# Causal mask by a constant from TensorE and max(., 0) in the copy, weight rounding on VectorE, new instruction order

## Chip, cores and metric

One Trainium2 chip, one program on all 8 cores, each with 2 of the 16 sequences. The metric is the device time in microseconds of the slowest core, the median over runs. Engines in the rows: PE is TensorE's matmul, PEld its weight load, DVE VectorE, ACT ScalarE, POOL GpSimd, SP SyncE.

## What is computed

A causal linear attention with random features, then a selective state-space mixer, with a quantised feed-forward network (FP4 in blocks of 16) behind each. Per sequence 256 tokens of 128 channels. Shortened:

```
# attention: 16 heads of 8, 64 features a head
xn = layernorm(x);  q, k, v = split(xn @ w_qkv.T + b_qkv)
feat(z) = (z/|z| @ omega)**2 * exp(clip(root2s * z/|z| @ omega - s, -20, 20)) * scale
S[t, u] = feat(q)[t] . feat(k)[u]   for u <= t, else 0
x1 = x + (S v / max(sum_u S, 1e-6)) @ w_out.T + b_out
# ffn, twice with the same weights: once behind attention, once behind the mixer
g, u = q4(xn) @ q4(w_gate).T, q4(xn) @ q4(w_up).T;  out = q4(silu(g) * u) @ q4(w_down).T
# mixer: 256 inner channels, 16 states
u = silu(conv4(x));  dt = softplus(dt_proj(...));  h = exp(dt*A) * h + dt*u*B;  y = sum_n h*C + u*D
out = glu(gelu((y * silu(z)) @ w_out)) + skip
```

All features are positive, so every score is 0 or more, and a score that the mask sets to 0 is one for which the key is later than the query.

## The kernel before

The program is written engine by engine: one list of calls for each of TensorE, VectorE, ScalarE, GpSimd and SyncE, executed strictly in the order written, with semaphores between them. No scheduler changes anything; the lists are the order. In the calls the first number is the sequence (0 or 1) of the core, the second the head pair, the state or the tile.

Attention works in head pairs, 8 a sequence. For a pair, TensorE projects queries and keys on omega (`project`, L1641, two pairs at a time), ScalarE writes exp and square (`features_in`, L776, L778), GpSimd clips (L595), VectorE multiplies (`features`, L1207), TensorE makes the scores of both heads in two banks of PSUM (`scores`, L1657 and L1661: per head 256 columns of queries against the first 128 keys, and 128 against the last 128). The two blocks on the diagonal go through VectorE, which multiplies them by a triangle of ones (`mask`, L1217); when that is done ScalarE copies the block between (`cross`, L788), 128 queries against 128 earlier keys. `context` (L1684) multiplies by v. Pairs 0 to 11 use two pairs of banks in turn, pairs 12 to 15 (the last four of sequence 1) only one (`score_bank`). Then `context_by_token`, `attention_out` (the division), `transpose_att`, `project_out` and `add_attention` (L1240).

The feed-forward weights are rounded once: scales and quotient on VectorE (`round_weights`, L1118 to L1134), then add, subtract and multiply on GpSimd (`round_weights` there, L582 to L589), in halves of 560 columns; `ffn_weights` turns them on TensorE.

The mixer makes x_dbl (B, C and the input of dt) on TensorE, ScalarE copies it (`copy_xdbl`, L898), SyncE stores B and C in DRAM and loads each row of them to all partitions (L472, L477), in groups of 4 states. `softplus_in`, `softplus_log` (L926, Ln) and `make_dt` give dt. Then for each of 16 states: decay = exp(dt*A) on ScalarE (L940), drive = dt*u*B on VectorE (`make_drive`, L1365) or, for states 3, 6, 9, 12, 15, on GpSimd (L604), a scan on VectorE (L1379), its product with C on GpSimd (`read_out`, L616), and the sum over states on TensorE (`sum_states`, L1803). A scan waits for the read-out three states back, a read-out for the sum three states back. `make_y`, `mix_out` (L1810), `gelu`, `glu_in` follow.

## Time and profile before

| | us |
|---|---|
| median of 3 runs | 207.32 (207.12 to 207.49) |
| profiled execution | 206.94 |
| its span, slowest core (core 4) | 205.2 |
| spans of the 8 cores | 201.9 to 205.2 |

The trace is that of core 4. The span runs from the core's first instruction to its last; the profiled execution took 1.74 us more than it. A trace gives for each instruction its start and its duration; rows of one kind are merged, with their count behind an x.
### The profile page before, as it was taken

The page shows a single profiled execution, that of the slowest core. Times are in us where ns is not written, and L with a number is a line of the kernel's source. Part 1 is how long each engine was busy: PE and PEld are TensorE (multiplying, and loading weights), DVE is VectorE, ACT ScalarE, POOL GpSimd, SP SyncE. Part 2 cuts the span into 40 slices and gives each one's busy share as a digit, 9 for nine tenths or more (in the row PEclk, how much of TensorE's full clock was granted, in tenths as well). Part 3 has the DMA queues.
Part 4 walks back from the last instruction along what each step waited for, and adds up shares of the span by engine and source line. Part 5 has one row for each costly group of instructions (what it writes and reads, how often), then busy time and mean ns, then how long its engine had stood idle before and what let it go on. Part 6 is the DMA issues. An engine that isn't in the chain of part 4 may idle for free.

```text
span 205.2 us, 2252 instructions; the slowest of 8 cores (201.9 to 205.2 us)
## 1 busy us (share of the span) xinstructions
PE 150.4 (73%) x613; PEld 81.5 (40%) x613; DVE 155.9 (76%) x292; ACT 107.9 (53%) x233; POOL 97.5 (47%) x126
## 2 busy tenths in 40 slices
PE   5897685999968538689527998847973976855694
PEld 2342353565635326365412472312310532522374
DVE  6587588466986788665389989899999946678880
ACT  2145576449863224434987667983653622529321
POOL 3602945716670021400049998867998494020700
PEclk9999588569999955969655699996698599585858
DMA  5771000000000000000699500499400000000001
GB/s 115 161 149 40 0 2 3 0 2 2 3 0 0 3 0 0 0 2 6 95 143 355 228 2 6 74 141 406 198 2 0 0 0 0 0 0 3 0 0 51
DMA packets 7549, 11.23 MB, mean 55 GB/s; under 512 B 2281, under 2 KB 5362, under 8 KB 7538
## 3 DMA queue, kind: packets, MB, share of 16 engines
q1 hardware_dynamic: 6994, 10.84, 21.0%
q10 hardware_dynamic: 544, 0.26, 0.4%
q8 instruction: 5, 0.08, 0.2%
q14 instruction: 6, 0.05, 0.1%
HBM read 10.77 MB, written 0.33 MB: 54 GB/s over the span
## 4 chain that ended last, share of the span: by engine, by line
PE 17%; DVE 11%; POOL 7%; issue 6%; ACT 5%; DMA 5%; DVEq 0%; POOLq 0%
PE bank L1803 6%; POOL read L616 5%; DMA c_row<-b_and_c_rows 5%; DVE state L1379 2%; PE bank L1755 2%; PE bank L1810 2%; POOL drive L604 1%; PE bank L1728 1%; DVE tanh_z L1394 1%; PE bank L1737 1%; PE bank L1817 1%; ACT bank L940 1%; PE bank L1585 1%; DVE tanh_z L1389 1%; PE bank L1768 1%
## 5 line engine op out<-in xcount | busy, mean ns | idle before, releaser
L1803 PE MATMUL bank<-read,ident 128*128 128x512 f32 x64 | 39.8, 743 | 7.9 <-POOL read L616 7.6
L616 POOL TENSOR_TENSOR read<-state,c_row 128x512 f32<-128x512 f32 x32 | 40.7, 1290 | 8.9 <-DVE state L1379 4.8
L1379 DVE TENSOR_TENSOR_SCAN state<-bank,drive 128x512 f32<-128x512 f32 x32 | 37.7, 1209 | 4.2 <-POOL drive L604 2.9
L940 ACT ACTIVATE bank<-conv,neg_a 128x255 f32<-128x255 f32 x64 | 27.8, 468 | 17.3 <-DVE state L1379 17.2
L1803 PEld LDWEIGHTS bank<-read,ident 128*128 128x128 f32 x64 | 13.3, 231 | 30.1 <-POOL read L616 21.6
L1217 DVE TENSOR_TENSOR s_sb<-bank,causal 128x512 f32<-128x512 f32 x16 | 11.0, 689 | 9.4 <-PE bank L1661 8.9
L595 POOL TENSOR_SCALAR expf<-expf 128x512 f32<-128x512 f32 x16 | 10.7, 666 | 15.3 <-ACT expf L776 14.8
L1657 PE MATMUL bank<-sqf 64*128 64x256 f32 x64 | 13.6, 507 | 4.7 <-ACT s_sb L788 2.5
L1207 DVE SCALAR_TENSOR_TENSOR sqf<-expf,scale_f,sqf 128x512 f32<-128x512 f32 x16 | 14.5, 932 | 2.7 <-POOL expf L595 2.7
L776 ACT ACTIVATE expf<-bank,minus_s,root2s 128x512 f32<-128x512 f32 x16 | 12.5, 780 | 5.6 <-PE bank L1641 5.6
L1365 DVE TENSOR_TENSOR drive<-bank,b_row 128x512 f32<-128x512 f32 x22 | 14.3, 672 | 0.7 <-DVE state L1379 0.5
L1641 PE MATMUL bank<-znt,omega 32*128 32x512 f32 x32 | 11.2, 777 | 3.7 <-ACT sqf L778 3.3
L1755 PE MATMUL bank<-wdown,ffn_ht 128*128 128x128 f32 (+1 forms) x48 | 11.7, 423 | 2.4 <-ACT ffn_ht L844 2.4
L604 POOL TENSOR_TENSOR drive<-half_x,b_row 128x512 f32<-128x512 f32 x10 | 12.7, 1272 | 0.7 <-DVE state L1379 0.7
L526 POOL TENSOR_SCALAR b_ln_rstd<-b_ln_mv 128x2 f32<-128x2 f32 x2 | 0.4, 191 | 24.8 <-DVE b_ln_mv L1157 24.8
L1755 PEld LDWEIGHTS bank<-wdown,ffn_ht 128*128 128x128 f32 (+1 forms) x48 | 10.3, 317 | 3.7 <-ACT ffn_ht L844 3.7
L1591 PE MATMUL bank<-ident 128*128 128x512 f32 x16 | 9.4, 719 | 2.4 <-POOL causal L504 2.4
L1657 PEld LDWEIGHTS bank<-sqf 64*128 64x128 f32 x64 | 6.1, 227 | 12.2 <-issue 7.6
L788 ACT ACTIVATE s_sb<-bank 128x256 f32<-128x256 f32 x16 | 6.2, 386 | 8.2 <-PE bank L1661 4.7
L1744 PE MATMUL bank<-ident,ffn_h 128*128 128x128 f32 (+1 forms) x24 | 5.8, 366 | 6.2 <-DVE ffn_h L1314 4.2
L778 ACT ACTIVATE sqf<-bank 128x512 f32<-128x512 f32 x16 | 9.6, 599 | 0.0
L1768 PE MATMUL bank<-xnt_b,wtap 128*128 128x256 f32 (+3 forms) x32 | 9.0, 445 | 0.7 <-ACT xnt_b L868 0.7
(191 smaller groups left out, 291.6 us busy)
## 6 DMA issues: line engine op xcount, KB each, us to landing
b_row<-b_and_c_rows SPq DMA_DIRECT2D x8, 512.0 KB, 11.0
c_row<-b_and_c_rows SPq DMA_DIRECT2D x8, 512.0 KB, 11.1
wtap<-conv_w_t_dram SPq DMA_DIRECT2D x1, 512.0 KB
xa<-x_dram ACTq DMA_DIRECT2D x2, 128.0 KB, 3.0
out_dram<-x SPq DMA_DIRECT2D x2, 128.0 KB, 1.9
wqkv<-w_qkv_t_dram SPq DMA_DIRECT2D x1, 192.0 KB
b_row<-w_down_dram SPq DMA_DIRECT2D x1, 176.0 KB, 4.0
omega<-omega_t_dram SPq DMA_DIRECT2D x1, 128.0 KB, 3.3
```

The source lines that it names most:

```text
L604: pool.tensor_tensor(drive[:, m % DRIVES], dtu_sb[:, b], b_row[:, s].unsqueeze(1).broadcast_to([P, DT, SEQ]), ALU.mult).then_inc(pool_driv ...
L616: pool.tensor_tensor(read[:, m % READ_BUFFERS], state[:, m % STATE_BUFFERS], c_row[:, s].unsqueeze(1).broadcast_to([P, DT, SEQ]), ALU.mult ...
L776: act.activation(expf[:, n % SLOT_BUFFERS], bank[:, PROJ_BANKS[n % 2]], ACT.Exp, bias=minus_s[:], scale=root2s[:]).then_inc(exp_done.sem, 1)
L940: last = act.activation(decay(m)[:, c, 1:], dt[:, b, c, 1:], ACT.Exp, scale=neg_a[:, c, s:s + 1])
L1207: dve.scalar_tensor_tensor(feat[:, n % SLOT_BUFFERS], expf[:, n % SLOT_BUFFERS], scale_f[:], sqf[:, n % SLOT_BUFFERS], ALU.mult, ALU.mult) ...
L1365: dve.tensor_tensor(drive[:, m % DRIVES], dtu(b), b_row[:, s].unsqueeze(1).broadcast_to([P, DT, SEQ]), ALU.mult).then_inc(drive_done, 1)
L1379: dve.tensor_tensor_scan(state[:, m % STATE_BUFFERS].rearrange("p c t -> p (c t)"), bank[:, FIRST_BANK[b] + m % DECAYS], drive[:, m % DRIV ...
L1641: pe.matmul(bank[:, PROJ_BANKS[j % 2]], omega[rows_of(j), j // 2 % 2], znt[rows_of(j), b], start=True, stop=True).then_inc(proj_ps.sem, 1)
L1657: pe.matmul(bank[:, score_bank(n) + h, 0:SEQ], f[:, SEQ:SEQ + P], f[:, 0:SEQ], start=True, stop=True)
L1755: last = pe.matmul(bank[:, f.down_bank, t * C:(t + 1) * C], f.ht[0:size, t, k], wdown[0:size, k], start=(k == 0), stop=(k == 2))
L1768: last = pe.matmul(bank[:, FIRST_BANK[b] + 2 + c, delay:SEQ], wtap[:, TAPS - 1 - delay, c * P:(c + 1) * P], xnt_b[:, b, 0:SEQ - delay], st ...
L1803: pe.matmul(bank[:, FIRST_BANK[b] + 3], ident[:], read[:, m % READ_BUFFERS].rearrange("p c t -> p (c t)"), start=(s == 0), stop=(s == STAT ...
```

## The change

1. A constant `beyond` (bf16, 128 x 384) holds -2^127 wherever the key is later than the query in the two diagonal blocks and 0 elsewhere. Ahead of each pair's scores TensorE multiplies it by the identity (`ident_16`) into both banks, and the score matmuls add to it. The copy out of PSUM is then max(., 0) over all 384 columns of both heads at once: ScalarE's Relu for 12 pairs, VectorE's for pairs 2, 6, 10 and 14. `mask` and `cross` are gone, and with them the wait of one for the other.
2. The new matmuls wait for the free bank only; the wait for the features stands behind them.
3. The six steps of weight rounding move from GpSimd to VectorE (`round_half`).
4. The constants take one memset and two selections more on GpSimd; what waits for them waits for 11 instead of 8.
5. A dummy Exp near the end (`load_exp_table`) is left out; before, it loaded the table of Exp between two Silu.
6. The lists of all engines are in a new order.

```diff
-BUILT = 8 + 3 + 2 + 1
+MASKS = 11
+BUILT = MASKS + 3 + 2 + 1
+BEYOND = -2.0 ** 127
+VECTOR_COPIES = (2, 6, 10, 14)
...
+                for first in (0, SEQ):
+                    block = beyond[:, first:first + P]
+                    pool.affine_select(out=block, in_=block, compare_op=ALU.is_ge, fill=BEYOND,
+                                       base=0, pattern=[[1, P]], channel_multiplier=-1
+                                       ).then_inc(built, 1)
...
-            def cross(b, j):
+            def copy_scores(b, j):
                 n = PAIRS * b + j
                 act.wait_ge(s_ps.sem, n + 1)
-                act.wait_ge(s_diag_done.sem, n + 1)
                 if n >= S_BUFFERS:
                     act.wait_ge(ctx_ps.sem, n + 1 - S_BUFFERS)
-                act.activation(s_sb[:, n % S_BUFFERS, :, P:SEQ],
-                               bank[:, score_bank(n):score_bank(n) + 2, P:SEQ],
-                               ACT.Copy).then_inc(s_cross_done.sem, 1)
+                act.activation(s_sb[:, n % S_BUFFERS],
+                               bank[:, score_bank(n):score_bank(n) + 2, 0:SEQ + P],
+                               ACT.Relu).then_inc(s_done, 1)
...
-            def mask(b, j):
+            def copy_scores(b, j):
                 n = PAIRS * b + j
                 dve.wait_ge(s_ps.sem, n + 1)
                 if n >= S_BUFFERS:
                     dve.wait_ge(ctx_ps.sem, n + 1 - S_BUFFERS)
-                dve.tensor_tensor(
-                    s_sb[:, n % S_BUFFERS].rearrange("p h (k t) -> p h k t", t=P)[:, :, 0:3:2],
-                    bank[:, score_bank(n):score_bank(n) + 2, 0:SEQ + P].rearrange(
-                        "p h (k t) -> p h k t", t=P)[:, :, 0:3:2],
-                    causal[:].unsqueeze(1).unsqueeze(1).broadcast_to([P, 2, TILES, P]), ALU.mult
-                ).then_inc(s_diag_done.sem, 1)
+                dve.tensor_scalar(s_sb[:, n % S_BUFFERS],
+                                  bank[:, score_bank(n):score_bank(n) + 2, 0:SEQ + P], 0.0, None,
+                                  ALU.max).then_inc(s_done_dve, 1)
...
                     pe.wait_ge(v_done.sem, v_done.at(n, TILES))
-                pe.wait_ge(feat_done.sem, n + 1)
                 out = pairs_out(n)
                 if out:
-                    pe.wait_ge(s_diag_done.sem, out)
-                    pe.wait_ge(s_cross_done.sem, out)
+                    wait_scores_out(out)
+                for h in range(2):
+                    pe.matmul(bank[:, score_bank(n) + h, 0:SEQ + P], ident_16[:], beyond[:],
+                              start=True, stop=False)
+                pe.wait_ge(feat_done.sem, n + 1)
                 for h in range(2):
                     f = feat[PH * h:PH * (h + 1), n % SLOT_BUFFERS]
                     pe.matmul(bank[:, score_bank(n) + h, 0:SEQ], f[:, SEQ:SEQ + P], f[:, 0:SEQ],
-                              start=True, stop=True)
+                              start=False, stop=False)
...
             keep_busy()
             keep_busy()
+            keep_busy()
+            spread_bias()
             transpose_xn(0)
-            spread_bias()
-            transpose_xn(1)
             qkv(0)
```

The first place is TensorE's last rounds of scores. Before, from the scores of its pair 5 (L1657, L1661) to the first network's gates (L1728); L1684 is context, L1585 the transposition of the network's input.

```order
L1657 MATMUL bank<-sqf 128x256 x2
L1661 MATMUL bank<-sqf 128x128 x2
L1684 MATMUL bank<-s_sb,vext 32x256 x4
L1684 MATMUL bank<-s_sb,vext 32x128 x4
L1657 MATMUL bank<-sqf 128x256 x2
L1661 MATMUL bank<-sqf 128x128 x2
L1684 MATMUL bank<-s_sb,vext 32x256 x4
L1684 MATMUL bank<-s_sb,vext 32x128 x4
L1657 MATMUL bank<-sqf 128x256 x2
L1661 MATMUL bank<-sqf 128x128 x2
L1585 MATMUL bank<-ident,ffn0_xq 128x128 x2
L1728 MATMUL bank<-wgate,ffn0_xqt 128x352 x2
```

Now, from the scores of the same pair 5 to the last scores; L1649 is the mask constant, L1654 and L1658 are scores, L1580 is the transposition, L1723 are gates, L1732 ups.

```order
L1649 MATMUL bank<-beyond_the_query,ident_16 128x384 x2
L1654 MATMUL bank<-sqf 128x256 x2
L1658 MATMUL bank<-sqf 128x128 x2
L1580 MATMUL bank<-ident,ffn0_xq 128x128 x2
L1723 MATMUL bank<-wgate,ffn0_xqt 128x352
L1649 MATMUL bank<-beyond_the_query,ident_16 128x384 x2
L1654 MATMUL bank<-sqf 128x256 x2
L1658 MATMUL bank<-sqf 128x128 x2
L1723 MATMUL bank<-wgate,ffn0_xqt 128x352
L1732 MATMUL bank<-wup,ffn0_xqt 128x352
L1649 MATMUL bank<-beyond_the_query,ident_16 128x384 x2
L1654 MATMUL bank<-sqf 128x256 x2
```

Each round of scores has two matmuls more in front, and the transposition, gates and ups of sequence 0 now stand between the last three rounds, where they stood behind the last.

The second place is VectorE's seam between the two sequences' scans. Before, from the second sequence's first `make_u` (L1330); L1379 is a scan, L1365 a drive, L1335 silu(z), L1343 and L1347 are `make_dt`.

```order
L1330 SCALAR_TENSOR_TENSOR u<-tanh_x,half_x 128x256
L1365 TENSOR_TENSOR drive<-bank,b_row 128x512
L1379 SCALAR_TENSOR_TENSOR state<-bank,drive 128x512
L1365 TENSOR_TENSOR drive<-bank,b_row 128x512
L1330 SCALAR_TENSOR_TENSOR u<-tanh_x,half_x 128x256
L1379 SCALAR_TENSOR_TENSOR state<-bank,drive 128x512 x2
L1365 TENSOR_TENSOR drive<-bank,b_row 128x512 x2
L1335 SCALAR_TENSOR_TENSOR silu_z<-tanh_z,bank 128x512
L1354 MEMSET bank 128x4
L1379 SCALAR_TENSOR_TENSOR state<-bank,drive 128x512 x2
L1343 TENSOR_TENSOR conv<-half_x,tanh_x 128x512
L1347 TENSOR_TENSOR half_x<-conv,u 128x512
```

Now (L1323 is `make_u`, L1372 a scan, L1358 a drive, L1328 silu(z), L1336 and L1340 `make_dt`):

```order
L1358 TENSOR_TENSOR drive<-bank,b_row 128x512
L1323 SCALAR_TENSOR_TENSOR u<-tanh_x,half_x 128x256
L1372 SCALAR_TENSOR_TENSOR state<-bank,drive 128x512
L1323 SCALAR_TENSOR_TENSOR u<-tanh_x,half_x 128x256
L1372 SCALAR_TENSOR_TENSOR state<-bank,drive 128x512
L1358 TENSOR_TENSOR drive<-bank,b_row 128x512
L1328 SCALAR_TENSOR_TENSOR silu_z<-tanh_z,bank 128x512
L1372 SCALAR_TENSOR_TENSOR state<-bank,drive 128x512 x2
L1347 MEMSET bank 128x4
L1336 TENSOR_TENSOR conv<-half_x,tanh_x 128x512
L1340 TENSOR_TENSOR half_x<-conv,u 128x512
L1358 TENSOR_TENSOR drive<-bank,b_row 128x512 x3
```

Both `make_u` stand two scans and a drive further back, all 16 scans stand ahead of `make_dt`, and three drives stand ahead of the second sequence's first scan. Before, scan 15 and one drive stood between `make_dt` and that scan.

The third place is TensorE near the end of the scans, from the long row of state sums (L1803, now L1798) to the last one; L1810 (now L1805) is `mix_out`, L1817 (L1812) `glu_in`. Before:

```order
L1803 MATMUL bank<-read,ident 128x512 x16
L1810 MATMUL bank<-tanh_z,wmix 128x256 x2
L1803 MATMUL bank<-read,ident 128x512 x3
L1817 MATMUL bank<-mix_t,wglu 128x256 x2
L1803 MATMUL bank<-read,ident 128x512 x2
L1585 MATMUL bank<-ident,mix_t 128x128 x2
L1803 MATMUL bank<-read,ident 128x512 x2
```

Now:

```order
L1798 MATMUL bank<-read,ident 128x512 x17
L1805 MATMUL bank<-tanh_z,wmix 128x256 x2
L1798 MATMUL bank<-read,ident 128x512
L1812 MATMUL bank<-mix_t,wglu 128x256 x2
L1798 MATMUL bank<-read,ident 128x512 x2
L1580 MATMUL bank<-ident,mix_t 128x128 x2
L1798 MATMUL bank<-read,ident 128x512 x2
```

`mix_out` of sequence 0 stands two state sums later, and `glu_in` one. On VectorE `make_y(0)` stands behind scan 12 of sequence 1 instead of in front of scan 11, and on GpSimd the last drive stands in front of read-out 13 instead of behind it. On ScalarE the copy of dt*u stands in front of the first decay of each sequence instead of behind it. The exponential of A's logarithm, which waits for the last weights, stands behind the second sequence's transposed q and k instead of in front of the first's.

## Rows read from the trace of the kernel before

**Rows 1.** The page's busy time, share of the span and instructions by engine.
```profile
PE 150.4 (73%) x613; PEld 81.5 (40%) x613; DVE 155.9 (76%) x292; ACT 107.9 (53%) x233; POOL 97.5 (47%) x126
```

**Rows 2.** Busy time by stage; columns: stretch, engines, PEclk, DMA share, GB/s.
```profile
18.50:66.00 47.50, 39.08 (x299) 23.24 (x300) 33.99 (x62) 29.23 (x59) 26.00 (x32) 0.82 0.00 1
66.00:106.00 40.00, 26.19 (x110) 17.61 (x108) 26.76 (x72) 19.58 (x45) 5.08 (x15) 0.75 0.17 24
106.00:139.40 33.40, 25.65 (x62) 11.24 (x62) 31.45 (x35) 24.88 (x55) 28.11 (x26) 0.84 0.55 143
139.40:169.80 30.40, 22.23 (x40) 8.71 (x40) 26.13 (x31) 14.14 (x31) 26.00 (x21) 0.78 0.23 92
169.80:205.20 35.40, 22.55 (x70) 14.34 (x68) 23.79 (x60) 13.84 (x30) 7.02 (x13) 0.71 0.03 8
```

**Rows 3.** The same view, one stretch inside the attention.
```profile
36.00:46.00 10.00, 10.00 (x57) 6.02 (x59) 5.18 (x7) 4.44 (x10) 4.29 (x5) 0.56 0.00 1
```

**Rows 4.** Groups by form, 18.5 to 66 us; columns as in the page's section 5.
```profile
L1217 DVE TENSOR_TENSOR s_sb<-bank,causal 128x512 f32<-128x512 f32 x16 | 11.0, 689 | 9.4 <-PE bank L1661 8.9 <-PE bank L1684 0.4
...
L778 ACT ACTIVATE sqf<-bank 128x512 f32<-128x512 f32 x16 | 9.6, 599 | 0.0
...
L788 ACT ACTIVATE s_sb<-bank 128x256 f32<-128x256 f32 x16 | 6.2, 386 | 8.2 <-PE bank L1661 4.7 <-DVE s_sb L1217 3.1 <-issue 0.3
...
L582 POOL TENSOR_TENSOR b_row<-b_row,c_row 128x560 f32<-128x560 f32 x2 | 2.7, 1362 | 8.9 <-DVE c_row L1134 8.8
```

**Rows 5.** The same view, 0 to 100 us.
```profile
L1128 DVE TENSOR_TENSOR b_row<-b_row,wscale 128x1120 f32<-128x1120 f32 x1 | 1.3, 1315 | 0.0
```

**Rows 6.** Waits, 18.5 to 66 and then 139.4 to 169.8 us; columns: who, total, times, longest.
```profile
PE bank L1641 <- ACT sqf L778: 3.3, 2, 2.7
ACT s_sb L788 <- DVE s_sb L1217: 3.1, 5, 1.0
...
DVE state L1379 <- POOL drive L604: 2.9, 1, 2.9
```

**Rows 7.** TensorE in order of time; columns: start, us, engine, line, operation, [idle before].
```profile
2.41 3.78 PE L1591 MATMUL bank<-ident 128*128 128x512 f32 x4 [2.41 <-POOL causal L504]
...
9.65 1.53 PE L1603 MATMUL bank<-wqkv,att_t 128*128 128x384 f32 x4
...
16.59 0.62 PE L1610 MATMUL bank<-ident,qk 128*128 128x128 f32 x4
...
18.48 1.13 PE L1641 MATMUL bank<-znt,omega 32*128 32x512 f32 x4 [0.41 <-ACT znt L765]
...
66.86 0.86 PE L1684 MATMUL bank<-s_sb,vext 128*32 128x256 f32 x16
```

**Rows 8.** VectorE in order of time, same columns.
```profile
56.29 0.41 DVE L1240 TENSOR_TENSOR x<-bank,xab 128x256 f32<-128x256 f32 x1
...
68.62 0.52 DVE L1296 TENSOR_TENSOR ffn_h<-ffn_h,bank 128x352 f32<-128x352 f32 x1 [0.63 <-PE bank L1737]
...
106.01 1.22 DVE L1379 TENSOR_TENSOR_SCAN state<-bank,drive 128x512 f32<-128x512 f32 x1
...
137.87 1.22 DVE L1379 TENSOR_TENSOR_SCAN state<-bank,drive 128x512 f32<-128x512 f32 x1
...
142.08 3.44 DVE L1379 TENSOR_TENSOR_SCAN state<-bank,drive 128x512 f32<-128x512 f32 x3
```

**Rows 9.** GpSimd in order of time, second sequence's read-outs 11 and 12.
```profile
160.32 1.27 POOL L616 TENSOR_TENSOR read<-state,c_row 128x512 f32<-128x512 f32 x1 [1.76 <-DVE state L1379]
163.11 1.26 POOL L616 TENSOR_TENSOR read<-state,c_row 128x512 f32<-128x512 f32 x1 [1.52 <-PE bank L1803]
```

**Rows 10.** ScalarE in order of time: copy of x_dbl, and Ln.
```profile
95.52 0.38 ACT L898 ACTIVATE xdbl<-bank 40x256 f32<-40x256 f32 x1 [1.18 <-PE bank L1786]
...
101.08 0.63 ACT L926 ACTIVATE half_x<-half_x 128x512 f32<-128x512 f32 x1
```

**Rows 11.** The chain that ended last; columns: start, us, what.
```profile
129.08 9.46 DMA c_row<-b_and_c_rows
```

More of the change, by code:

```diff
@@ L1135, in round_weights, with round_half @@
                                       ).then_inc(derived, 1)
+            def round_half(n, part):
+                half = (6 * P + HID) // 2
+                cols = slice(half * part, half * (part + 1))
+                wq, wr = wnat[:, cols], wround[:, cols]
+                if n == 0:
+                    dve.wait_ge(derived, DERIVED)
+                    dve.tensor_tensor(wq, wq, wr, ALU.add).then_inc(rounded[part], 1)
+                elif n == 1:
+                    dve.wait_ge(rounded[part], 1)
+                    dve.tensor_tensor(wq, wq, wr, ALU.subtract).then_inc(rounded[part], 1)
+                elif n == 2:
+                    dve.wait_ge(rounded[part], 2)
+                    scales = wscale[:, half // FP4_BLOCK * part:half // FP4_BLOCK * (part + 1), 0]
+                    dve.tensor_tensor(blocks(wq), blocks(wq), across(scales, half // FP4_BLOCK),
+                                       ALU.mult).then_inc(rounded[part], 1)
             def scale_weights():
@@ L1573, in _, with wait_scores_out @@
         def _(pe):
+            def wait_scores_out(n):
+                by_vector = sum(m in VECTOR_COPIES for m in range(n))
+                if n > by_vector:
+                    pe.wait_ge(s_done, n - by_vector)
+                if by_vector:
+                    pe.wait_ge(s_done_dve, by_vector)
             def spread_bias():
-                pe.wait_ge(built, 8)
+                pe.wait_ge(built, MASKS)
                 pe.wait_ge(qkv_loaded, 16 * QKV_LOADS)
@@ L1835, in _ @@
             keep_busy()
+            transpose_xn(1)
+            keep_busy()
             qkv(1)
[L1837 to L1838 removed]
             transpose_zn(0)
@@ L1846, in _ @@
             scores(0, 2)
+            scores(0, 3)
+            project(0, 3)
             context(0, 0)
-            project(0, 3)
-            scores(0, 3)
             transpose_zn(1)
+            context(0, 1)
             scores(0, 4)
@@ L1853, in _ @@
             scores(0, 5)
-            context(0, 1)
-            ffn_weights(0)
             scores(0, 6)
@@ L1858, in _ @@
             project(1, 1)
-            ffn_weights(1)
+            ffn_weights(0)
             context(0, 2)
             context(0, 3)
+            ffn_weights(1)
             scores(1, 0)
+            ffn_weights(2)
+            context_by_token(0)
+            scores(1, 1)
+            transpose_att(0)
             project(1, 2)
-            scores(1, 1)
-            context_by_token(0)
+            project_out(0)
             scores(1, 2)
-            ffn_weights(2)
+            context(1, 0)
+            scores(1, 3)
+            scores(1, 4)
             project(1, 3)
-            transpose_att(0)
-            scores(1, 3)
-            project_out(0)
-            scores(1, 4)
-            context(1, 0)
+            context(1, 1)
             scores(1, 5)
-            context(1, 1)
-            scores(1, 6)
-            context(1, 2)
-            scores(1, 7)
             transpose_xq(0, 0)
             gates(0, 0, 0)
+            scores(1, 6)
             gates(0, 0, 1)
+            ups(0, 0, 0)
+            scores(1, 7)
+            ups(0, 0, 1)
+            context(1, 2)
             context(1, 3)
-            ups(0, 0, 0)
-            ups(0, 0, 1)
             context_by_token(1)
@@ L1893, in _ @@
             gates(1, 0, 0)
-            gates(1, 0, 1)
             ups(1, 0, 0)
```

282 lines of the change are left out of this document (123 added, 159 removed).

## The prediction

> **What bounds the kernel now.** I read the page's first lines, then the busy times by stage, then waits and costs inside the first stage, then the moments at which the stages hand over. No engine is full over the span: VectorE 155.9 us and TensorE 150.4 us of 205.2 [rows 1]. So each stage has to be read alone [rows 2]. From 18.5 to 66 us (attention, 47.5 us) TensorE is busy 39.08, VectorE 33.99, ScalarE 29.23 and GpSimd 26.00: TensorE is nearest to full, and its granted clock is 0.82. From 36 to 46 us it is busy 10.00 of 10.00 at 0.56 [rows 3]: there TensorE is the limit, and it is one because it runs mostly at 1.2 GHz. From 66 to 106 us nothing is full: chains of small dependent steps set the end. From 106 to 139.4 us (scans of the first sequence) VectorE is busy 31.45 of 33.4. From 139.4 to 169.8 us (scans of the second) VectorE has 26.13 and GpSimd 26.00 of 30.4; GpSimd's is a chain of 21 instructions, 16 read-outs and 5 drives, of 1.24 us each. After that comes the tail, 35.4 us.
>
> The time is therefore what these five stages add up to, and I take the change stage by stage. I call S the start of the first scan (106.01 in [rows 8]).
>
> **Opening, to the first projection (18.48, [rows 7]).** GpSimd builds one more constant and makes two more selections ahead of the first matmul; TensorE starts at 2.41 behind eight such instructions, so 0.3 us each gives +0.6. Then come three warming matmul groups and the bias in front of the first transpose, where there were two. The first two took 3.78 together [rows 7]; a third costs between half of one of these (0.94) and all of it (1.9); I take 0.94, since it is the last. Moving the bias ahead hides the later transpose. The first projection of queries and keys, 9.65 before, comes at about 10.6. VectorE's long clearing is behind the first statistics now; that makes the normalised input late by some 2 us, but it is awaited only behind these matmuls. Then the chain is as before, plus the second sequence's normalisation (0.6) that now stands in it on VectorE, minus 0.6 that ScalarE spends today waiting for the exponential of A's logarithm with the transposed q and k ready (transposes end at 17.21, first projection 18.48, a copy of 0.6 between, [rows 7]). Net **+1.0**, bounds 0 and +2.
>
> **Attention.** What goes: 16 maskings on VectorE of 0.689 = 11.0 us, 16 copies on ScalarE of 0.386 = 6.2, and six rounding steps on GpSimd, at least 1.36 each [rows 4]. What comes:
> - ScalarE copies 12 pairs of 768 elements. The rows for 256 and 512 elements are 0.386 and 0.599 [rows 4], so 0.213 per 256, and 0.81 for 768: 9.7 us, net +3.5 on an engine with 18 us to spare. It loses its wait for the masking, 3.1 us [rows 6].
> - VectorE copies 4 pairs. Nothing in the trace is a copy of PSUM of this size. Two rows bound it: the 512-element masking, 0.689, and its extension at one element a cycle (1120 elements took 1.315 [rows 5], so 1.03 ns each): 0.69+0.26 = 0.95. I take 0.95, since the source is the same memory. 3.8 us.
> - Six rounding steps of 560 on VectorE: half of 1.315 and a fixed part, 0.66 to 0.75 each; 4.3 us. Net on VectorE -11.0+3.8+4.3 = -2.9. GpSimd's long tensor steps no longer run beside the features; a gain from that I count at nothing, since no row separates it.
> - TensorE gets 32 matmuls of 384 bf16 columns. No row shows a bf16 matmul. A 384-column f32 matmul leaves four records in 1.53 for two matmuls, 0.38 each; a 128-column one takes 0.155 (0.62 for four) [rows 7]. So one costs 0.155 to 0.38, 5.0 to 12.2 us in all. I take 0.19, half an f32 record, since a column is half the bytes: 6.1 us. They stand ahead of the wait for the features, so they fall partly into the 8.4 us in which TensorE idles in this stage.
>
> The last two points decide the stage. With f the share at 1.2 GHz, 0.82 = 1-f/2 gives f = 0.36; 14 of the 39.1 busy us ran at half speed. At 2.4 GHz throughout, the stage would hold 32 us of work, with the new matmuls 38. At today's clock it would hold 39.1+6.1/0.82 = 46.5 of 47.5. The row shows what went before the drop: between 28 and 36 us TensorE waited again and again, 3.3 us in all for squares alone [rows 6]. Features no longer queue behind the second sequence's root of norms, and the new matmuls fill a part of such waits, so I expect the stretch at 0.56 to run mostly at 2.4 GHz: its 10 us hold 10 x 0.56 = 5.6 us of work, -4.4. Half of the new matmuls of the first ten pairs are not hidden, 10 x 0.19 = +1.9. The wait for the masking goes, -3.1. With the +1.0 this puts the first sequence's attention sum, 56.29 today [rows 8], at **51.7**.
>
> The Trainium skill, TensorE: Matmul & The Clock Gate, "Part 1: The HAM clock gate", says that the slow state is the default and that activity lifts it. By that rule the new matmuls in front of waits would be worth something of their own; the trace agrees so far as its 0.56 follows a stretch with waits. The same page's "Back-to-back issue gap" gives a bf16 matmul N/2.4 + 2.5 ns. By that the new ones would take 0.16 each, an estimate of 5.2 us in all in place of 6.1; no row here can show it.
>
> **From there to S.** Most of the 4.6 is given back. The last four pairs have one pair of banks: copy (0.81 or 0.95), two new matmuls (0.38), scores, and so on in a ring, where masking, copy and scores stood (0.69+0.39). That is +0.1 a round, and the input transposition and gates of the first sequence now lie inside. I put the last context matmuls at 66.8, where they are (66.86 [rows 7]). What is left comes from VectorE's order: the first hidden scaling starts at about 64.7 instead of 68.62 [rows 8], both end before the second context is ready, so the second sequence's division comes 1.7 earlier and the first rounding needs no longer stand behind the addition. I carry 2.0 to the small matrix x_dbl, whose copy is at 95.52 [rows 10], so its rows leave 2.0 earlier too. Behind Ln (101.08 [rows 10]) today 4.3 us pass from its end to S, for a table, a decay, a copy and a drive beside dt; new are the same steps, the copy ahead of the table and the decay last, for which I take as long. S moves by **-1.9**, to 104.1; bounds -4.5 (all arrives) and +1.
>
> **Scans.** Between S and the second sequence's first scan lie 31.86 us (137.87 [rows 8]). Now the 16 scans, 1.15 each in a row of three [rows 8], and eight drives are followed by dt, Ln stands later by two scans, and the second table load no longer overlaps dt, about 31.3; but drives 1 and 2 lie before it. The rows of C for it left at 129.08 and took 9.46 [rows 11]; they leave at S+23.1 now as then, so GpSimd starts at S+32.6 instead of 33.4: -0.8. Its 21 instructions need 26.0 us and took 30.4 [rows 2]. The idle 4.4 has two big parts: 1.76 for a scan behind the first sequence's y, and 1.52 for the state sums, which TensorE held back behind the mixer's output matmul [rows 9]. Both now come later, where the drive fills the gap; the last drive stands ahead of read-out 13, so the last scan does not wait 2.9 us for it [rows 6]. I leave 2.0 of the 4.4: -2.4. Together **-3.2**, bounds 0 and -5.
>
> **Tail.** The extra Exp and two table loads are gone from ScalarE, but VectorE and TensorE end the chain: 0 to -1, I take **-0.1**.
>
> Sum: -1.9-3.2-0.1 = -5.2. The profiled execution took 206.94 (span 205.2 and 1.74 around it), so 201.7; the median is 0.4 above it: **202.1**.
>
> **Rivals.**
> - The clock does not rise. Then the new matmuls cost 12 in a full stage and the masking's removal only offsets it: S stays at 106, the scans give 3.2: 204.2. For it: every later stage has a mean of 0.71 to 0.84 [rows 2]. 0.16.
> - The attention gain arrives whole, S at -4.5: 199.5. For it: stage two holds idle time everywhere. Against: the ring. 0.11.
> - The reordering of scans does nothing, since VectorE is full there: only -1.9, 205.4. 0.09.
> - Slower: the second sequence's u stands behind two more scans and a drive (2.9 us). If this reaches x_dbl, the rows of C leave 2.9 later, GpSimd's chain starts 2.1 later than today instead of 0.8 earlier, and with the idle time unchanged the end is -1.9+2.1+1.0 of a read-out missed = +1.2: 208.5. It decides from where x_dbl's copy lies later than S+23.5. 0.13.
> - Gains and losses meet, within 0.2% of the median (about what a measurement tells from no change): 0.07.
>
> My forecast has the rest, 0.44, with 200.4 to 203.8 as its own range. Faster by over 0.2%: 0.44+0.16+0.11+0.09 = 0.80. For the range I reach from the second rival's side, 199.0, to 206.6, leaving out the slower case and most of the equal one.
>
> **What would show it.** Granted clock near 1 between 34 and 46 us; matmul records of 0.16 to 0.2; VectorE copies near 0.95; attention sum near 51.7, last context near 67.6, S near 104.1; GpSimd idle of some 2 us in the second scans. Wrong: TensorE busy at half clock through 30 to 50 us, or x_dbl of the second sequence later than S+23.5.

## The result, and the profile after

The changed kernel takes 210.2 us (median of 6 runs, 209.29 to 213.77) against 207.41 for the kernel before beside it: ratio 1.0144, 95% interval 1.0107 to 1.0181. It is slower by 2.8 us, where 5.2 less were forecast. (Ratios leave disturbed executions out, with only two left of e2, e3, e9 and e12, while the medians of times and the profiles of e2, e3 and e9 hold them, so a ratio is the number to compare.) The profiled execution took 210.39; its span is 208.6 on core 1, 3.4 more than before.

The spans of the cores are the first thing to read: core, span, mean granted TensorE clock.
```profile
core 1: 208.6 us, clock 0.815
...
core 5: 199.3 us, clock 0.863
```
Seven cores have 205.3 to 208.6 us. Core 5, with the same program, is 6 to 9 us shorter, near the forecast. What it does otherwise is the key to this case. The stages of the slowest core, cut at the same events as [rows 2] (first scan, start and end of GpSimd's second chain; columns as there), and the stretch of [rows 3]:
```profile
18.50:66.00 47.50, 44.34 (x335) 23.83 (x339) 36.95 (x69) 35.05 (x62) 16.43 (x24) 0.93 0.01 2
66.00:102.60 36.60, 23.54 (x118) 16.48 (x106) 24.72 (x65) 18.38 (x41) 8.47 (x20) 0.70 0.18 28
102.60:142.20 39.60, 29.78 (x62) 12.77 (x62) 33.49 (x35) 24.64 (x54) 26.39 (x21) 0.76 0.54 157
142.20:173.90 31.70, 22.56 (x39) 8.28 (x40) 27.01 (x29) 15.15 (x33) 25.87 (x21) 0.79 0.10 39
173.90:208.60 34.70, 20.48 (x70) 12.99 (x68) 23.55 (x60) 11.07 (x27) 6.46 (x12) 0.78 0.03 8
...
36.00:46.00 10.00, 10.00 (x101) 5.50 (x101) 7.72 (x9) 7.98 (x14) 4.65 (x7) 1.00 0.00 2
```
Attention went as forecast: granted clock 0.93 (0.82 before), 1.00 between 36 and 46 us (0.56), and the hand-over to the next stage comes earlier. The third stage is where the time goes: 39.60 us, 33.40 before. The new operations, as groups by form of 18.5 to 66 us, answer to [rows 4]:
```profile
L772 ACT ACTIVATE s_sb<-bank 128x768 f32<-128x768 f32 x12 | 9.7, 810 | 3.7 <-PE bank L1658 3.6
L1649 PE MATMUL bank<-beyond_the_query,ident 128*128 128x384 bf16 x32 | 8.6, 353 | 0.0
...
L1213 DVE TENSOR_SCALAR s_sb<-bank 128x768 f32<-128x768 f32 x4 | 3.8, 956 | 2.1 <-PE bank L1658 2.1
```
A record of 0.353 us is not the cost of a mask matmul, because such records overlap. In order of time, at a clock of 1.00:
```profile
46.27 0.49 PE L1649 MATMUL bank<-beyond_the_query,ident 128*128 128x384 bf16 x2
46.68 0.70 PE L1654 MATMUL bank<-sqf 64*128 64x256 f32 x4
```
Two records of 0.33 us end after 0.49, so the second starts 0.16 behind the first, and the scores start 0.41 behind it: 0.16 to 0.2 each.

VectorE in order of time answers to [rows 8]: the attention sum, the first scan, the seam between the sequences with the two halves of u, dt's two products and the second sequence's first scans, and the product behind y.
```profile
51.83 0.42 DVE L1233 TENSOR_TENSOR x<-bank,xab 128x256 f32<-128x256 f32 x1 [1.01 <-PE bank L1707]
...
102.59 2.34 DVE L1372 TENSOR_TENSOR_SCAN state<-bank,drive 128x512 f32<-128x512 f32 x2 [0.23 <-ACT bank L924]
...
121.05 3.04 DVE L1323 SCALAR_TENSOR_TENSOR u<-tanh_x,half_x 128x256 f32<-128x256 f32 x1
...
125.15 0.39 DVE L1323 SCALAR_TENSOR_TENSOR u<-tanh_x,half_x 128x256 f32<-128x256 f32 x1
...
134.92 1.46 DVE L1336 TENSOR_TENSOR conv<-half_x,tanh_x 128x512 f32<-128x512 f32 x1 [3.38 <-ACT half_x L910]
136.41 1.64 DVE L1340 TENSOR_TENSOR half_x<-conv,u 128x512 f32<-128x512 f32 x1
...
140.90 3.45 DVE L1372 TENSOR_TENSOR_SCAN state<-bank,drive 128x512 f32<-128x512 f32 x3 [0.30 <-ACT bank L924]
...
161.54 3.29 DVE L1387 TENSOR_TENSOR tanh_z<-tanh_z,silu_z 128x512 f32<-128x512 f32 x1
```
S is 102.59, 3.4 earlier than before. Then the seam: the two halves of u are the same instruction on the same shape and take 3.04 and 0.39 us. The second sequence's first scan is at S+38.3, before it was at S+31.86; the seam below is this time. The sum is: S -3.42, the seam +6.45, from there to the end +0.37 (67.33 before, 67.70 now), together +3.4.

Why 3.04? GpSimd on the same core, in order of time:
```profile
120.11 1.26 POOL L600 TENSOR_TENSOR drive<-half_x,b_row 128x512 f32<-128x512 f32 x1
121.34 2.47 POOL L612 TENSOR_TENSOR read<-state,c_row 128x512 f32<-128x512 f32 x2
...
158.12 4.94 POOL L612 TENSOR_TENSOR read<-state,c_row 128x512 f32<-128x512 f32 x4
163.01 1.26 POOL L600 TENSOR_TENSOR drive<-half_x,b_row 128x512 f32<-128x512 f32 x1
```
GpSimd works without a gap until 123.81; u ends at 124.09, that is 0.28 later. The product behind y starts at 161.54 and ends at 164.83; GpSimd's five instructions there, without a gap, end at 164.27. Drives and scans, which read one operand from PSUM, keep 0.67 and 1.2 us beside the same GpSimd work. The kernel before has the same spread in smaller size. VectorE, then GpSimd, on core 4:
```profile
121.78 0.40 DVE L1330 SCALAR_TENSOR_TENSOR u<-tanh_x,half_x 128x256 f32<-128x256 f32 x1
...
124.60 1.50 DVE L1330 SCALAR_TENSOR_TENSOR u<-tanh_x,half_x 128x256 f32<-128x256 f32 x1
...
134.43 1.64 DVE L1347 TENSOR_TENSOR half_x<-conv,u 128x512 f32<-128x512 f32 x1
...
157.43 1.68 DVE L1394 TENSOR_TENSOR tanh_z<-tanh_z,silu_z 128x512 f32<-128x512 f32 x1
```
```profile
123.32 3.90 POOL L616 TENSOR_TENSOR read<-state,c_row 128x512 f32<-128x512 f32 x3
```
There the u of 1.50 ends at 126.10, while GpSimd's row of three read-outs runs on without a gap to 127.22. So u can also be let in between two GpSimd instructions, before the row ends. Core 5 of the changed kernel, VectorE and then GpSimd, shows that too:
```profile
core 5 of [0, 1, 2, 3, 4, 5, 6, 7], span 199.3 us
...
120.05 0.58 DVE L1323 SCALAR_TENSOR_TENSOR u<-tanh_x,half_x 128x256 f32<-128x256 f32 x1
...
121.69 0.39 DVE L1323 SCALAR_TENSOR_TENSOR u<-tanh_x,half_x 128x256 f32<-128x256 f32 x1
```
```profile
119.08 1.28 POOL L600 TENSOR_TENSOR drive<-half_x,b_row 128x512 f32<-128x512 f32 x1
120.31 2.91 POOL L612 TENSOR_TENSOR read<-state,c_row 128x512 f32<-128x512 f32 x2
```
Its second sequence's first scan is at 133.95 with S at 101.29: S+32.66. On the seven others u took 3.02 to 3.05 and the scan stands at S+37.9 to S+38.8.

The rest of the 5.7 us between these cores comes behind the first 2.46. TensorE on core 1, in order of time:
```profile
119.80 1.88 PE L1798 MATMUL bank<-read,ident 128*128 128x512 f32 x4
124.15 0.62 PE L1781 MATMUL bank<-u,wx 128*40 128x256 f32 x2 [2.48 <-DVE u L1323]
125.60 1.07 PE L1781 MATMUL bank<-u,wx 128*40 128x256 f32 x2 [0.82 <-DVE u L1323]
126.60 2.08 PE L1798 MATMUL bank<-read,ident 128*128 128x512 f32 x2
128.61 2.07 PE L1788 MATMUL bank<-xdbl,wdt 8*128 8x256 f32 x4
```
and on core 5:
```profile
118.80 1.88 PE L1798 MATMUL bank<-read,ident 128*128 128x512 f32 x4
120.69 0.63 PE L1781 MATMUL bank<-u,wx 128*40 128x256 f32 x2
122.14 0.63 PE L1781 MATMUL bank<-u,wx 128*40 128x256 f32 x2 [0.82 <-DVE u L1323]
122.70 1.12 PE L1798 MATMUL bank<-read,ident 128*128 128x512 f32 x2
123.75 1.12 PE L1788 MATMUL bank<-xdbl,wdt 8*128 8x256 f32 x4
```
x_dbl now stands in front of the state sums on TensorE, so its wait for u (2.48 + 0.82) is everyone's. Behind it the granted clock falls: the dt matmuls take 2.07 (1.12 on core 5), a sum 2.08 (1.12); the clock of 120 to 130 us is 0.74 on core 1 and 1.00 on core 5. From u's start to dt's first product go 13.87 us here and 9.07 there: 2.46 is u itself, 2.3 the rest of this way, in which the clock is low. Then dt's products, late, meet GpSimd's last read-outs, which are late too: 1.46 + 1.64 for 1.25 + 0.69, +1.2 with the gaps.

The Trainium skill, SBUF — State Buffer, "SBUF: two separate sides", says that VectorE and GpSimd share one pair of SBUF ports as an exclusive lock: a VectorE instruction with two SBUF inputs and a GpSimd instruction that reads SBUF don't share it, one blocks the other for the whole instruction. The trace agrees in kind (u and dt's and y's products have two SBUF inputs and stretch; drives and scans have one in PSUM and do not). In size u was held for more than one GpSimd instruction, 2.65 us.

### The profile page after: what moved, and what is told of

Its sections match the earlier page's. It is cut to its first block and busy times, and to the rows that moved or that the text cites. A ratio compares the mean times of both kernels' runs of the same rounds, so it can differ in the third digit from the quotient of the medians.

```text
span 208.6 us, 2282 instructions; the slowest of 8 cores (199.3 to 208.6 us)
## 1 busy us (share of the span) xinstructions
PE 154.9 (74%) x645; PEld 80.4 (39%) x645; DVE 156.8 (75%) x286; ACT 109.0 (52%) x226; POOL 89.7 (43%) x123
## 5 line engine op out<-in xcount | busy, mean ns | idle before, releaser
L1798 PE MATMUL bank<-read,ident 128*128 128x512 f32 x64 | 42.6, 783 | 10.1 <-POOL read L612 9.4
L1372 DVE TENSOR_TENSOR_SCAN state<-bank,drive 128x512 f32<-128x512 f32 x32 | 37.7, 1210 | 1.1 <-ACT bank L924 0.5
L1798 PEld LDWEIGHTS bank<-read,ident 128*128 128x128 f32 x64 | 13.7, 240 | 34.2 <-POOL read L612 20.9
L1203 DVE SCALAR_TENSOR_TENSOR sqf<-expf,scale_f,sqf 128x512 f32<-128x512 f32 x16 | 13.6, 866 | 4.1 <-POOL expf L591 4.1
L1358 DVE TENSOR_TENSOR drive<-bank,b_row 128x512 f32<-128x512 f32 x22 | 14.2, 676 | 2.1 <-ACT bank L887 1.4
L1586 PE MATMUL bank<-ident 128*128 128x512 f32 x16 | 10.3, 777 | 3.2 <-POOL beyond_the_query L516 3.2
L1654 PE MATMUL bank<-sqf 64*128 64x256 f32 x64 | 12.0, 452 | 0.0
L1636 PE MATMUL bank<-znt,omega 32*128 32x512 f32 x32 | 10.0, 700 | 2.7 <-ACT sqf L763 2.7
L772 ACT ACTIVATE s_sb<-bank 128x768 f32<-128x768 f32 x12 | 9.7, 810 | 3.7 <-PE bank L1658 3.6
L1723 PE MATMUL bank<-wgate,ffn_xqt 128*128 128x352 f32 x16 | 8.6, 624 | 1.9 <-ACT ffn_xqt L800 1.9
L1649 PE MATMUL bank<-beyond_the_query,ident 128*128 128x384 bf16 x32 | 8.6, 353 | 0.0
L1732 PE MATMUL bank<-wup,ffn_xqt 128*128 128x352 f32 x16 | 8.1, 606 | 0.0
```

Of the source, the lines that this page charges most:

```text
L1203: dve.scalar_tensor_tensor(feat[:, n % SLOT_BUFFERS], expf[:, n % SLOT_BUFFERS], scale_f[:], sqf[:, n % SLOT_BUFFERS], ALU.mult, ALU.mult) ...
L1358: dve.tensor_tensor(drive[:, m % DRIVES], dtu(b), b_row[:, s].unsqueeze(1).broadcast_to([P, DT, SEQ]), ALU.mult).then_inc(drive_done, 1)
L1372: dve.tensor_tensor_scan(state[:, m % STATE_BUFFERS].rearrange("p c t -> p (c t)"), bank[:, FIRST_BANK[b] + m % DECAYS], drive[:, m % DRIV ...
L1654: pe.matmul(bank[:, score_bank(n) + h, 0:SEQ], f[:, SEQ:SEQ + P], f[:, 0:SEQ], start=False, stop=False)
L1723: pe.matmul(bank[:, f.gate_bank[layer] + t, 0:HID], f.xqt[:, t * P:(t + 1) * P], wgate[:], start=True, stop=True).then_inc(f.gates_ps.sem, 1)
L1798: pe.matmul(bank[:, FIRST_BANK[b] + 3], ident[:], read[:, m % READ_BUFFERS].rearrange("p c t -> p (c t)"), start=(s == 0), stop=(s == STAT ...
```

## Experiments

The table gives the medians over the eight cores of each profiled execution, and the ratio to the kernel before with its interval. "S to end" includes the seam.

```
kernel                        S       seam    S to end   ratio (95%)
before                        105.2   31.1    97.9       1
after                         101.3   38.1    104.8      1.0144 (1.0107 to 1.0181)
e1 wait for u                 101.2   32.3    97.5       0.9794 (0.9708 to 0.9880)
e2 waits for u and y          101.0   32.3    96.0       0.9748 (0.9689 to 0.9806)
e3 old scans                  101.3   30.9    96.9       0.9773 (0.9708 to 0.9838)
e4 before, new scans          105.2   37.1    102.6      1.0204 (1.0100 to 1.0308)
e5 old seam, new scans, y     100.9   32.2    94.8       0.9729 (0.9659 to 0.9798)
e6 wait for u one later       101.3   36.7    103.2      (one run, 208.01 us)
e7 before, new mask           105.4   31.1    96.9       0.9956 (0.9917 to 0.9994)
e8 mask behind the wait       101.1   37.0    101.2      1.0155 (1.0072 to 1.0238)
e9 e5, waits for u and dt     101.4   31.0    94.1       0.9657 (0.9598 to 0.9716)
e10 before, three waits       104.6   30.2    95.0       0.9855 (0.9819 to 0.9890)
e11 e2, rounding on GpSimd    103.9   32.3    96.0       0.9895 (0.9851 to 0.9940)
e12 e2, old opening           102.3   32.3    96.2       0.9740 (0.9693 to 0.9786)
```

**One wait of GpSimd.** Nothing is moved; GpSimd only pauses until u's first half is there.
```diff
+            def wait_u(b, c):
+                pool.wait_ge(u_done.sem, u_done.at(b, c + 1))
...
             make_drive(0, 12)
+            wait_u(1, 0)
             read_out(0, 10)
```

> The changed kernel, in which GpSimd waits for the second sequence's u(1, 0) ahead of read_out(0, 10). Theory A (shared SBUF access): a VectorE instruction that reads both operands from SBUF and meets a GpSimd run without a gap waits until that run ends; u took 3.04 us on seven cores (GpSimd's run ended at 123.81, u at 124.09) and 0.58 on core 5, where it began in a gap. By A u takes about 0.4 us on all cores, the second sequence's first scan comes at S+33 as on core 5 (S+32.66) instead of S+38.3, and the time is 204 to 206 us against 210.2. Theory B (order): u and x_dbl simply stand too late in the orders; then u gets short, but the first scan stays at S+36 or later and the time within 1 us of 209. Theory C: GpSimd loses in its own chain what VectorE gains: 210.

u takes 0.58 to 0.60 on all eight cores, the seam is 32.3 (32.3 to 33.3), and the kernel is 2.1% faster than before instead of 1.4% slower: 203.22 us. GpSimd on core 1 pays 0.36 (the profile names TensorE as its releaser, but it goes on at 121.99, right behind u's end at 121.91):
```profile
120.35 1.28 POOL L600 TENSOR_TENSOR drive<-half_x,b_row 128x512 f32<-128x512 f32 x1
121.99 2.67 POOL L621 TENSOR_TENSOR read<-state,c_row 128x512 f32<-128x512 f32 x2 [0.36 <-PE bank L1807]
```
Of the three, A names the cause; B (order) and C (GpSimd loses the same) fall. The time came out 0.8 us below A's range. Two details of A go too far: u needn't wait for the end of GpSimd's row, as the kernel before shows, and core 5's u began beside a row that has no gap either (below, under what is open).

**A second wait, for y**, ahead of read_out(1, 12).
```diff
+            wait_y(0)
             read_out(1, 12)
```

> The same, and GpSimd also waits for the first sequence's y ahead of read_out(1, 12). Theory A: y's multiplication took 3.29 us (it ended at 164.83, GpSimd's run at 164.23) and takes 0.7 here; scan 13 starts 2.4 earlier, GpSimd loses about 0.5 and its idle of 1.76 and 0.72 goes; 1 to 2 us less than with the wait for u alone, 202.5 to 204.5. Theory B: no further gain, since the last read-outs are set by TensorE's sums (3.34 of idle before the last one), so within 0.5 of the run with one wait.

y's product takes 0.84 to 0.86 on all cores (3.29 on six of eight with one wait). S to the end is 1.5 shorter in the median; the ratio, 0.9748, is lower by half a per cent, but the intervals overlap. So A's second gain shows in the profiles and not beyond doubt in the times.

**Old scan orders.** Below is VectorE's piece; the other three engines likewise.
```diff
+            scan(0, 9)
+            make_u(1, 0)
             make_drive(0, 10)
+            scan(0, 10)
             make_drive(0, 11)
-            scan(0, 9)
-            scan(0, 10)
+            make_u(1, 1)
             scan(0, 11)
+            scan(0, 12)
             make_drive(0, 13)
-            make_u(1, 0)
-            scan(0, 12)
-            make_u(1, 1)
-            scan(0, 13)
             make_drive(0, 14)
```

> The changed kernel with the orders of the kernel before on all four engines from the first drive and scan to the last read-out; attention, masks, rounding and tail stay changed. If the loss is in the scans alone, the gain of the attention (S 3.4 us earlier) stays: 203.5 to 204.5 us. If the first part's gain is given back wherever the scans stand (the rows of C, the clock), 207.

The first part's gain stays: S 101.3, ratio 0.9773, which is better than the 203.5 to 204.5 us expected (0.9773 of 206.75 is 202.1). The seam is 30.9.

**The kernel before with the new scan orders** (the same edit the other way round).

> The kernel before with only the changed orders from the first drive and scan to the last read-out. If the loss comes from these orders alone: first scan of the second sequence 6 us later against S, 210 to 214 us. If it needs the changed arrival of the first part (which moves u against GpSimd's runs), u is short as before and the time 206 to 208.

212.0 us, 2% slower; u takes 3.03 to 3.05 on all eight cores, at quite other moments (S 101.3 to 107.7). The loss belongs to these orders, without anything of the first part. With the same u two groups of four cores part here: where the clock of S+18 to S+30 is 0.86 the seam is 36.1 to 36.2, where it is 0.66 the seam is 38.0 to 38.1.

**Old orders up to the seam, new ones behind it, and the wait for y.**
```diff
             scan(0, 14)
+            make_dt(1)
             scan(0, 15)
-            clear_decay(1)
-            make_dt(1)
             make_drive(1, 0)
```

> The changed kernel with the old orders from the first sequence's first drive to the second's, the changed orders behind them, and GpSimd's wait for the first sequence's y ahead of read_out(1, 12). From the two parts measured apart: first scan to second sequence's first scan 30.9 us (old orders) in place of 32.3 (changed with the wait for u), and from there to the end 62.3 (changed with the wait for y) in place of 65.2 (old): 1.4 us below the run with two waits, 2.9 below the run with the old scans, 200.5 to 202.5 us. Rival: the shares do not add, since GpSimd's rows of C set the start of the second part, then 203 to 204.

202.36 us in the median and 0.9729, in the range. The seam is 32.2 for the 30.9 expected, since three drives now stand ahead of the scan; from there to the end it takes 62.6, and S to the end is 94.8 for 96.0 (e2) and 96.9 (e3). The shares add only in part.

**The wait one read-out later**: the dose of the theory.
```diff
             read_out(0, 10)
+            wait_u(1, 0)
             read_out(0, 11)
```

> The wait for u(1, 0) stands one read-out later, ahead of read_out(0, 11). Theory A (VectorE waits until GpSimd's unbroken run ends, then needs its 0.4): u takes one read-out of 1.24 us more than the 0.59 measured with the wait ahead of read_out(0, 10): 1.8 us. If instead the two share the memory at a slower rate while both run, u of 256 columns takes the same 0.6 to 0.8 whichever read-out follows.

u takes 1.81 to 1.82 on all eight cores, where 1.8 was forecast. VectorE, then GpSimd, on core 5:
```profile
core 5 of [0, 1, 2, 3, 4, 5, 6, 7], span 206.2 us
...
120.32 1.82 DVE L1332 SCALAR_TENSOR_TENSOR u<-tanh_x,half_x 128x256 f32<-128x256 f32 x1
```
```profile
119.36 1.26 POOL L600 TENSOR_TENSOR drive<-half_x,b_row 128x512 f32<-128x512 f32 x1
120.59 1.25 POOL L621 TENSOR_TENSOR read<-state,c_row 128x512 f32<-128x512 f32 x1
122.21 1.26 POOL L621 TENSOR_TENSOR read<-state,c_row 128x512 f32<-128x512 f32 x1 [0.36 <-DVE u L1332]
```
u waits through all of the read-out at 120.59. A slower shared rate is excluded. And 1.23 us more of u made the seam 4.3 longer in the median (36.7 for 32.3). It need not: on core 0, with the same 1.81, the clock of S+18 to S+30 stayed at 1.00 and the seam is 33.5, 1.2 longer; on the others the clock is 0.67 to 0.86 and the seam 35.1 to 37.3. What the delay costs beyond itself goes with the clock, and with dt's products, which met GpSimd again on six of the eight cores.

**The mask alone**: the kernel before with its own orders and rounding. The dummy Exp is left out too.
```diff
-            cross(0, 0)
-            cross(0, 1)
+            copy_scores(0, 0)
+            copy_scores(0, 1)
...
-            mask(0, 0)
...
-            mask(0, 1)
...
+            copy_scores(0, 2)
```

> Orders of the kernel before on all engines, rounding on GpSimd as before; changed are the mask (constant under the scores, max in the copy, four pairs on VectorE, twelve on ScalarE) and the extra table load, which is left out. If the mask's form is what moved S by -3.4, S comes 2.5 to 3.5 earlier than in the kernel before, and the time is 203.5 to 205. If the gain is that of the new order and of the rounding on VectorE, S stays within 1 us of before and the time is 206 to 208; it may get worse, since 12 us of matmuls stand in a stretch at half clock.

The slowest core, TensorE's clock at 30 to 40 us (the last column but two), the mask alone and then the kernel before:
```profile
30.00:40.00 10.00, 8.62 (x69) 4.99 (x70) 8.15 (x17) 7.42 (x13) 4.72 (x5) 0.99 0.01 2
```
```profile
30.00:40.00 10.00, 7.55 (x46) 3.94 (x40) 7.46 (x14) 5.40 (x11) 6.43 (x7) 0.72 0.01 2
```
The clock is 0.99 to 1.00 on all eight cores (before 0.72 to 0.93), and S doesn't come earlier: 105.4 for 105.2. The attention sum stands at 55.4 to 58.0 (before 54.2 to 57.3). So in the old orders the mask's form brings the clock up and S gains nothing; that its own matmuls fill the gain is likely, but wasn't measured apart. 0.4% is left, and the dummy Exp may have a part in it. What the mask does in the new orders was not tested.

**The mask behind the wait for the features.**
```diff
-                for h in range(2):
-                    pe.matmul(bank[:, score_bank(n) + h, 0:SEQ + P], ident_16[:], beyond[:],
-                              start=True, stop=False)
                 pe.wait_ge(feat_done.sem, n + 1)
+                for h in range(2):
+                    pe.matmul(bank[:, score_bank(n) + h, 0:SEQ + P], ident_16[:], beyond[:],
+                              start=True, stop=False)
```

> The changed kernel, in which TensorE puts the mask into the banks behind the wait for the features and not ahead of it. If the mask's matmuls keep the granted clock up by filling waits, TensorE between 30 and 50 us falls below 0.8 on most cores (now near 1 on most), S moves 3 to 7 us later, 212 to 217. If they merely take idle time, S moves later by at most 1.5 us (some 3 exposed pairs of 0.43), and the time is 210 to 212.

S and the time don't move: S 101.1, clock 0.99 to 1.00 from 40 to 50 us and, on seven cores, from 30; 210.3 us. Where the mask's matmuls stand does not matter. (S to the end is 101.2 for 104.8: on four cores the clock of S+18 to S+30 is 0.86, dt's second product takes 0.69 and the seam is 36.0.) A single core fell to 0.50 between 30 and 40 us and had S at 106.7; the same drop hit one core each of e1, e2 and e3 (S 108.1 to 108.2) and of e6 (0.53, S 106.5).

**All of it, with two more waits**, for u(1, 1) and for dt's product.
```diff
             read_out(0, 8)
+            wait_u(1, 1)
             read_out(0, 9)
...
+            wait_dtu(1)
             read_out(0, 14)
```

> The combined orders (old to the second sequence's first drive, changed behind it, wait for y) and two more waits of GpSimd: for the second u(1, 1), 1.46 us before, ahead of read_out(0, 9), and for the product of dt and u, 0.95 + 1.64, ahead of read_out(0, 14). Theory A (VectorE gets to its SBUF operands only where GpSimd pauses): u(1, 1) 0.57, dt 0.7 to 0.95 + 0.69, the second sequence's first scan 1.5 to 2.5 us earlier than the 31.95 us behind the first that the combination without them has, and 200 to 201.5 us in all. Rival: GpSimd's own chain is as long as VectorE's here, the waits cost it 0.5 to 1 each, and the time stays at 202 or rises to 203.

VectorE on core 1:
```profile
118.07 0.42 DVE L1333 SCALAR_TENSOR_TENSOR u<-tanh_x,half_x 128x256 f32<-128x256 f32 x1
...
126.28 0.69 DVE L1346 TENSOR_TENSOR conv<-half_x,tanh_x 128x512 f32<-128x512 f32 x1 [0.74 <-ACT half_x L921]
127.00 0.69 DVE L1350 TENSOR_TENSOR half_x<-conv,u 128x512 f32<-128x512 f32 x1
```
The second u 0.42, dt 0.69 + 0.69, ratio 0.9657: the lowest ratio, 3.4% below the kernel before and 4.8% below the change, though its interval overlaps e5's. The seam is 31.0, 1 us below the 31.95 of the expectation, where 1.5 to 2.5 were expected.

**Three waits in the kernel before, and nothing else.**
```diff
+            wait_u(1, 1)
             read_out(0, 9)
...
+            wait_dtu(1)
             read_out(0, 14)
...
+            wait_y(0)
             read_out(1, 10)
```

> The kernel before with nothing but three waits of GpSimd: for u(1, 1) ahead of read_out(0, 9), for the product of dt and u ahead of read_out(0, 14), for y ahead of read_out(1, 10). Theory A: u(1, 1) 0.6 instead of 1.46, dt's product 0.69 instead of 1.64, y 0.85 instead of 1.68; together 2.5 us of VectorE's path, of which 1 to 2 arrive: 205 to 206 against 207. Rival: no change, since GpSimd gives up as much.

203.78 us, 0.9855, over 1 us better than expected. The kernel before paid for the same collisions too: u 1.46, dt 1.64, y 1.68 became 0.42, 0.69 and 0.69.

**Rounding back on GpSimd**, on top of the two waits.
```diff
             constants_of_features()
+            round_weights(0, 0)
...
-            round_half(0, 1)
             features(0, 0)
```

> The changed kernel with the waits for u and y, and the six rounding steps back on GpSimd. Of the 3.4 us by which the first scan comes earlier the mask's form alone gave none (S 104.2 to 108.5 with it, 103.6 to 106.6 without). If it is the order, S stays at 100.4 to 102.7 and the time at 202 to 203.5. If it is VectorE's rounding (GpSimd's steps delay the clipping of features), S goes back to 103 to 105 and the time to 204 to 206.

S goes to 103.9 and the ratio to 0.9895: 2.9 us of S belong to the rounding, in the new orders. Between 18.5 and 66 us VectorE waits 6.9 to 9.9 us for GpSimd's clipping, and 3.1 to 3.2 with the rounding on VectorE (e2, where one core has 5.8).

**The old opening**, on top of the two waits.
```diff
             keep_busy()
-            keep_busy()
-            spread_bias()
             transpose_xn(0)
+            spread_bias()
+            transpose_xn(1)
             qkv(0)
```

> The changed kernel with the waits for u and y, and the old order of the opening on TensorE, VectorE and ScalarE (two warming groups instead of three ahead of the first transpose; the long clearing first). If the +1.4 of the opening (first projection 19.86 for 18.48) is carried to the end, S comes 1 us earlier, 99.5 to 101.5, and the time is 201 to 202.5. If something later sets S, it stays within 0.4 of 100.4 to 102.7. If the third warming group keeps the clock up, the granted clock of 20 to 40 us falls on more cores and S rises to 106 to 108 there.

In the medians over the cores the first projection comes 0.3 earlier (18.9 for 19.2), S is 102.3 for 101.0, and the ratio is the same (0.9740). The clock of 20 to 30 us is 0.52 to 0.66 on seven of eight cores, in e2 0.79 to 0.83 on all; the one core of e12 at 0.83 has S at 99.8. In the changed kernel three cores are at 0.66, with S at 102.6 to 103.5, and five at 0.83, with S at 100.5 to 101.3. S thus goes with this clock more than with the start, but it didn't rise to the expected 106 to 108. The times can't tell the two openings apart.

## Why the prediction was wrong, by its own steps

- **Opening +1.0**: +1.4 between the two slowest cores (18.48 and 19.86), but no change between kernels: over the eight cores the first projection starts at 18.48 to 21.35 before and at 18.70 to 19.89 now, 19.5 and 19.4 in the medians. That the slowest cores agree with the term is luck.
- **Attention sum at 51.7**: 51.83 (in the medians over the cores 50.5, for 56.2 before), and copies of 0.810 and 0.956 as worked out. A mask matmul costs 0.16 to 0.2 where 0.19 was put in, and 0.16 was the estimate beside it. The reasons fared otherwise. The clock rose as forecast, but the mask with its clock brings nothing to S in the old orders (e7), and the rounding on VectorE, whose gain was counted at nothing for want of a row, brings 2.9 in the new ones (e11).
- **S -1.9**: -3.4 on the slowest core, -3.9 in the medians; within the bounds, but the rounding that makes most of it was not in the sum.
- **Scans together -3.2: the step that failed.** It put the second sequence's first scan at about S+31.3; it came at S+38.3. The count of scans and drives was right, and x_dbl's order costs little: with u at its short length the same orders give 32.3 (e1), for 30.9 with the old ones (e3). Missing was the price of u and of dt's and y's products, which the working took as fixed. They are VectorE instructions with two SBUF operands; where they meet GpSimd instructions that are already in a row, they wait for one or more of these: 3.04 for 0.39. The trace of before had the sign of it: it shows one form of instruction at 0.40 and 1.50, and that spread wasn't asked after. In the terms of the step: GpSimd's second chain starts at S+39.6, where the step had S+32.6, and its idle time is 5.8 (31.70 less 25.87), where 2.0 was put down. That half holds once y is free too; the same chain in e2, on the slowest core:
```profile
141.79:169.29 27.50, 19.96 (x40) 7.05 (x40) 24.69 (x29) 15.15 (x33) 25.87 (x21) 0.88 0.10 42
```
27.50 us with 1.6 idle. The old orders with y's wait take 28.9 to 29.8 (e10), so 1.4 or more of this belongs to the new order; without y's wait the new order takes 29.9 to 31.7 and the old 29.5 to 30.8, and nothing is gained.
- **Tail -0.1**: 34.70 us for 35.40, inside the bounds, at a clock of 0.78 for 0.71; what belongs to the load that was left out was not tested by itself.
- **The slower rival** (0.13) named the place, and its threshold was passed: x_dbl's copy at 126.71 is S+24.1, for S+23.5. Its mechanism, u behind two more scans and a drive, is not what cost the time: in e1 u stands in that same place, x_dbl's copy is at S+21.5, and the kernel is faster than before. Its price, 208.5, was also 1.7 short; it had neither the fall of the clock nor the second collision.
- The rivals on the clock and on the whole gain arriving fell with the sum. Attention did go near the latter: S at 101.3 in the median.

Still open: what lets VectorE in between two GpSimd instructions. On core 5 u began 0.3 before the end of the same GpSimd instruction as on core 1 (ends 120.36 and 121.37), the next read-outs follow without a gap on both, and the sum that the second of them awaits had ended on TensorE 0.6 behind u's start on both (120.68 and 121.68). Yet u got in at once on the one and waited for both read-outs on the other. So neither the moment, nor a gap, nor whether GpSimd's waits are met tells the two apart. In e4 and e8 all sixteen cores waited like core 1. Why a single core now and then falls to half clock at 30 to 40 us was not settled either.

## What to carry to other kernels

Where one form of instruction has two durations in a trace, find out why before moving it; 0.40 and 1.50 of one instruction stood for a cost that one wait took from a ratio of 1.0144 to 0.9794. A short VectorE instruction with both operands in SBUF, put on the critical path beside a row of GpSimd instructions, should get its gap by a wait on GpSimd, which costs GpSimd about 0.4 us and gave VectorE 2.5. Compare the cores of one execution: the odd one is an experiment that has already been run. And compare a term with its spread over the cores before calling it met.
